# A sum on VectorE replaced by accumulating DMAs in a stencil and adapter kernel

### What is the reference?

```python
Af, Bf = A_grid[None] * f[:, None], B_grid[None] * f[:, None]
gradv_Af  = _grad(Af[:, 0], 1) + _grad(Af[:, 1], 2)
gradvv_Bf = _grad2(Bf[:, 0], 1) + _grad2(Bf[:, 1], 2) + _grad(_grad(Bf[:, 2], 2), 1) + _grad(_grad(Bf[:, 2], 1), 2)
x = maximum(f + (-gradv_Af + gradvv_Bf * 0.5) * dt[:, None, None], 0.0)
hidden = gelu(x @ down_W.T + down_b)
hidden = hidden @ expert_W[id].T + expert_b[id] + domain_emb[id]
y = hidden @ up_W.T + up_b + x
out = (y - mean(y)) * rsqrt(var(y) + eps) * gamma + beta
```

### What does the change do?

U += D is made for all columns of both halves by a DMA from SBUF to SBUF that adds into its destination, issued by GpSimd. GpSimd's Yp product of a half and what follows it now stand behind three waits on VectorE (edges of D, D, U). TensorE no longer transposes D, takes V before U, and waits for the DMA before the first U block of each half.

```diff
@@ GpSimd, products(b, k, h)
                 pool.tensor_tensor(out=Ym[:, h, :, a:a + n], in0=u[:, k, :, lo:lo + n], in1=c_ym[:, :, lo:lo + n], op=ALU.mult)
+
+                pool.wait_ge(s["edges_done"], b * 2 + (h + 1))
+                pool.wait_ge(s["d_done"], b * 2 + (h + 1))
+                pool.wait_ge(s["xp_done"], b * 2 + (h + 1))
                 lo, n = (1, H) if h == 0 else (H + 1, H - 1)
                 last = pool.tensor_tensor(out=Yp[:, h, :, 0:n], in0=u[:, k, :, lo:lo + n], in1=c_yp[:, :, lo:lo + n], op=ALU.mult)
                 if h == 0:
                     pool.wait_ge(s["w_ready"], b * 2 + 1)
                     last = pool.tensor_tensor(out=C[:, h, :, :], in0=f[:, k, :, J], in1=W[:, :, :], op=ALU.mult)
                 last.then_inc(s["y_done"], 1)
+                pool.dma_start(U[:, h, :, :].rearrange("p t j -> p (t j)"), D[:, h, :, :].rearrange("p t j -> p (t j)"),
+                               accum_op=ALU.add).then_inc(u_added[h], 16)
@@ TensorE, stencil(b, k, h)
                     for t in range(T):
-                        add(U[:, h, t, loc], (t - 1) % T, shift_up if t == 0 else ident)
-                    if c:
-                        for t in range(T):
-                            add(D[:, h, t, loc], (t - 1) % T, shift_up if t == 0 else ident)
-
+                        add(V[:, h, t, loc], (t + 1) % T, shift_down if t == T - 1 else ident)
+                    if c % 2 == 0:
+
+                        pe.wait_ge(u_added[h], (b + 1) * 16)
                     for t in range(T):
-                        last = add(V[:, h, t, loc], (t + 1) % T, shift_down if t == T - 1 else ident, stop=(t == T - 1))
+                        last = add(U[:, h, t, loc], (t - 1) % T, shift_up if t == 0 else ident, stop=(t == T - 1))
                     last.then_inc(s["x_ready"], 1)
@@ VectorE, row_terms(b, k, h)
-                if h == 0:
-
-                    dve.wait_ge(s["xp_done"], n + 1)
-                    dve.tensor_tensor(out=U[:, h, :, 0:P], in0=U[:, h, :, 0:P], in1=D[:, h, :, 0:P], op=ALU.add)
```

More of the change, by code:

```diff
@@ L127, in stencil_adapter_kernel @@
         f_in = [sem(f"f_in{k}") for k in range(2)]
+        u_added = [sem(f"u_added{h}") for h in range(2)]
         comb_in = [sem(f"comb_in{k}") for k in range(2)]
```

### What did one profiled run look like?

One profiled execution on the slowest core, in us unless ns is written; L12 is line 12 of the kernel. 1 busy time (PEld: TensorE's weight loads), 2 busy tenths in 40 slices (PEclk: granted clock), 3 DMA queues, 4 the chain that ended last, 5 costly groups with the idle time before them and its releaser, 6 DMA issues. The chain is left out here.

```text
span 748.3 us, 13582 instructions
## 1 busy us (share of the span) xinstructions
PE 653.9 (87%) x4273; PEld 504.2 (67%) x4273; DVE 712.2 (95%) x885; ACT 568.2 (76%) x1069; POOL 517.2 (69%) x493
## 2 busy tenths in 40 slices
PE   2367999999999999999999999999999999999994
PEld 1127777667676776677777776677777766767772
DVE  5967899999999999999999999999999999999975
ACT  3555798777777887777778977777779877777674
POOL 2625777777887777778877777778777777788721
PEclk9988999999999999999999999999999999999998
DMA  7984123323323233233232332232323332323122
GB/s 309 239 267 157 57 99 128 128 74 124 126 98 115 95 126 126 82 114 126 98 122 88 126 126 95 101 126 98 126 88 122 126 108 88 126 110 115 37 119 85
DMA packets 29153, 90.29 MB, mean 121 GB/s; under 512 B 7721, under 2 KB 8272, under 8 KB 24400
## 3 DMA queue, kind: packets, MB, share of 16 engines
q1 hardware_dynamic: 28848, 89.55, 34.2%
q10 hardware_dynamic: 288, 0.52, 0.2%
HBM read 51.74 MB, written 38.31 MB: 120 GB/s over the span
## 5 line engine op out<-in xcount | busy, mean ns | idle before, releaser
L368 ACT ACTIVATE u_ps<-f,dts 128x1024 f32<-128x1024 f32 x64 | 71.5, 1118 | 121.4 <-DVE V L757 121.4
L318 POOL TENSOR_TENSOR var<-squares,one_over_d 128x2 f32<-128x2 f32 x64 | 40.9, 640 | 166.4 <-PE x_ps L532 143.2
L309 POOL TENSOR_TENSOR Yp<-u,c_yp 128x1024 f32<-128x1024 f32 x64 | 153.1, 2391 | 0.0
L307 POOL TENSOR_TENSOR Ym<-u,c_ym 128x1020 f32<-128x1020 f32 x64 | 151.3, 2363 | 0.0
L567 PE MATMUL y_ps<-comb,hT 128*128 128x512 f32 x256 | 131.1, 594 | 0.8 <-ACT hT L473 0.8
L532 PE MATMUL x_ps<-wide,C 128*128 128x128 f32 x512 | 79.4, 277 | 51.0 <-ACT hT L473 47.6
L577 PE MATMUL x_ps<-xT,downT 128*128 128x512 f32 x256 | 115.2, 593 | 0.7 <-ACT xT L449 0.7
L532 PEld LDWEIGHTS x_ps<-wide,C 128*128 128x128 f32 x512 | 60.0, 141 | 75.3 <-ACT hT L473 54.7
L569 PEld LDWEIGHTS y_ps<-wide,xbT 128*128 128x128 f32 x512 | 64.1, 140 | 67.5 <-issue 67.5
L778 DVE SCALAR_TENSOR_TENSOR y_ps<-y_ps,neg_mean,gamma 128x512 f32<-128x512 f32 x128 | 90.2, 751 | 4.0 <-ACT spent L429 3.9
L792 DVE SCALAR_TENSOR_TENSOR g<-y_ps,rstd,beta 128x512 f32<-128x512 f32 x128 | 89.4, 739 | 2.2 <-POOL rstd L322 2.1
(11 more groups left out here) (103 smaller groups left out, 1438.2 us busy)
## 6 DMA issues: line engine op xcount, KB each, us to landing
f<-in_x_dram SPq DMA_DIRECT2D x32, 1024.0 KB, 4.8
out_dram<-g SPq DMA_DIRECT2D x64, 512.0 KB, 2.7
comb<-comb_dram SPq DMA_DIRECT2D x32, 258.0 KB, 2.7
comb_dram<-staged SPq DMA_DIRECT2D x18, 258.0 KB, 2.8
c_xp<-in_L_cond_B_grid_dram SPq DMA_DIRECT2D x1, 1024.0 KB, 4.9
c_xm<-in_L_cond_A_grid_dram SPq DMA_DIRECT2D x1, 1024.0 KB, 6.9
c_yp<-in_L_cond_B_grid_dram SPq DMA_DIRECT2D x1, 1024.0 KB, 9.0
c_ym<-in_L_cond_A_grid_dram SPq DMA_DIRECT2D x1, 1024.0 KB, 11.0
```

The lines of the kernel that those rows point to most:

```text
L307: pool.tensor_tensor(out=Ym[:, h, :, a:a + n], in0=u[:, k, :, lo:lo + n], in1=c_ym[:, :, lo:lo + n], op=ALU.mult)
L309: last = pool.tensor_tensor(out=Yp[:, h, :, 0:n], in0=u[:, k, :, lo:lo + n], in1=c_yp[:, :, lo:lo + n], op=ALU.mult)
```

### How fast was the old version?

| | |
|---|---|
| time, median of 3 runs | 752.17 us (749.31 to 752.56) |
| span of the profiled execution | 748.3 us |
| VectorE (DVE) busy | 712.2 us, 95% |
| TensorE matmul (PE) busy | 653.9 us, 87% |
| ScalarE (ACT) busy | 568.2 us, 76% |
| GpSimd (POOL) busy | 517.2 us, 69% |
| 512 KB store of an output, issue to landing | 2.7 us median, 64 of them |

### What was expected?

The prediction took VectorE to bound the steady state, at 21.30 us a batch. Net +1.8 us in the first half and +0.2 in the second gave +2.0 us over 32 batches, +64 us, about 816, leaned to 820; range 772 to 865.

### Did it help?

Slower: a run takes 7.3% more time than it did.

| | before | changed |
|---|---|---|
| time, median | 752.15 us (4 runs, 749.31 to 752.56) | 805.8 us (4 runs, 801.84 to 807.99) |
| span of the profiled execution | 748.3 us | 800.0 us |
| VectorE busy | 712.2 us, 95% | 698.0 us, 87% |
| GpSimd busy | 517.2 us, 69% | 532.4 us, 67% |
| one batch, mean of batches 4 to 30 | 21.29 us | 23.05 us |

The changed kernel takes 1.073 times as long (95% interval 1.069 to 1.076). The time of the changed kernel's profiled execution was 801.84 us. The last row of the table comes from the trace: the starts of VectorE's first-half Z product in batches 4 and 31, divided by 27 (changed: 130.46 and 752.76 us).

What follows compares the result with a forecast made beforehand.

Steps and rivals of the forecast that it cites:

- First half, +1.8 us: First half of a batch: VectorE waits 2.5 us for rstd behind GpSimd's Yp, C and DMA issue; net +1.8 us.
- The guess of 1 us: GpSimd's queue, first half: issuing the accumulating DMA takes 1 us, an estimate that no profile row gave.
- Second half, +0.2 us: Second half: first half's D gets about 1.0 us back, VectorE's C product is held some 1.2 us; net +0.2 us.
- the lean: Accumulating DMA's landing, at 4 to 6 us, delays TensorE's last terms; for that the forecast leans slightly up to 820 us.
- The way to the other side: Issue costs GpSimd almost nothing, C isn't held: 1.5 us wait against 1.7 saved, -0.2 us a batch, 746 us; faster 0.06.

### Why was the prediction right?

The change was forecast at 820 us in a range of 772 to 865, slower with a chance of 0.89; it measured 805.8 us. The main cause of the outcome is the place of three waits: GpSimd waits for VectorE's D and edges before its Yp product, so that Yp, C and the DMA's issue all stand between VectorE's edges and the rstd that VectorE needs next, and VectorE's own C product meets GpSimd's Yp. With the DMAs kept and only these waits moved to just ahead of the issue, the kernel took 746.8 us in place of 805.8.

**What bounds.** The forecast took VectorE as full and TensorE and GpSimd as not: right. VectorE lost 14 us of busy time in the whole kernel (712.2 to 698.0) and TensorE twelve transposes a batch, and the time rose all the same, because VectorE was made to wait.

**First half, +1.8 us.** The forecast added two GpSimd products, an issue of 1 us and 1.24 us for rstd to 7.0 us, against 5.22 us of VectorE's work before. The trace has 6.96 us from the edges' end (411.98) to the output (418.94), a wait of 2.02 us, and the half longer by 1.81 us. The wait itself was forecast at 2.5 us and is shorter, because taking out the 0.68 us addition shortened VectorE's chain by only 0.38 us. From the start of its u_ps product to the start of V it was 1.73 us (367.01 to 368.74) and is 1.35 us (411.90 to 413.25), with a short gap ahead of V where the addition had stood. This doesn't touch the sum: its term is 7.0 less 5.22 us, however that splits into a wait and a shorter chain.

**The issue.** The guess of 1 us was near: the row is 0.92 us. GpSimd's next instruction, var, the first of three small ones that make rstd, starts 0.65 us after the issue's start, but takes 0.50 us there and 0.19 us in the kernel without the DMAs, so the chain is longer by about 0.96 us. Taking the DMA out altogether, waits left in place, cut the wait for rstd from 2.02 to 1.04 us and the time to 771.1 us. So 35 us go when the DMAs go, and 20 us over the kernel before (750.95 beside these runs) stay with no DMA in the kernel. But the issue costs only where it stands in the chain: with all 64 DMAs kept and the waits moved behind the products, nothing is lost.

**Second half, +0.2 us.** The forecast had two terms: D of the first half would get back the 1.0 us for which GpSimd's C product held it up, and VectorE's C product would be held 1.2 us by the delayed Yp. Both are in the trace: D fell from 2.24 to 1.21 us, C rose from 1.22 to 2.46 us. A third was missing. The small Z product fell from 1.74 to 1.45 us; in both kernels it ends with GpSimd's Ym product (361.19 and 361.16 us before, 407.11 and 407.09 us in the changed one). With it the stretch came to -0.07 us in place of +0.2. These are one effect in three places: the two engines don't run side by side when VectorE reads two tiles in SBUF and GpSimd reads SBUF. The Trainium skill, page "SBUF — State Buffer", section "Who interferes with whom", says that a VectorE instruction with two SBUF inputs contends with a GpSimd instruction that reads SBUF, and that issue order decides who blocks. By that rule, the traces agree: 1.21 us alone, 2.46 us behind a product of GpSimd, and V, which reads PSUM and one SBUF tile, took 1.2 us in all of them. It also held the other way: without the DMA, GpSimd's 0.20 us var took 1.19 us behind VectorE's C.

**The landing.** The forecast put the adding DMA at 4 to 6 us and leaned up by 4 us for it. It lands after 4.8 us, and the lean was a step that missed: with the DMA sent into a tile that nobody reads and TensorE not waiting for it, the kernel took 803.3 us. TensorE's waits for the landing, 62 us between 100 and 700 us, cost at most the 2.5 us between these two times at 23 us a batch. Whether they count at a shorter batch stays open. With rstd of the second half made ahead of the waits, the 2.0 us wait for it was gone and the kernel took 783.0 us, so only 23 us came back of some 63. TensorE's wait for the DMA grew to 76 us over the same stretch there, but the largest new cost on VectorE is its second-half D, held by GpSimd's Ym: 2.86 us in place of 1.27.

**The sum.** Forecast: 2.0 us a batch, 32 batches, 816 us, then 820, which is 68 us over the kernel before. Measured: 1.75 us a batch, or 47.3 us over the 27 batches counted and 53.7 us in the whole kernel. The first half's term was right (1.8 and 1.81 us). The terms that were mis-sized are the second half's, 0.27 us a batch or 8.6 us in 32, for want of the small Z product, and the lean of 4 us for the landing. Together they are 12.6 of the 14 us by which the forecast was too high.

**The way to the other side.** The forecast's way to a faster kernel was an issue that costs almost nothing and a C product that isn't held: 746 us. A cheap issue alone doesn't make it happen: with no issue at all the kernel took 771.1 us, and C was still held (2.48 us). Another place for the waits does: 746.8 us, 0.6% under the kernel before. That this is near the forecast's 746 is chance, as it is a different kernel. Of the 0.68 us addition only 0.29 us a batch remains in the mean (21.29 to 21.00), since the chain shortens by only 0.38 us, VectorE's second-half D is now held (1.43 us in place of 1.22 in a typical batch, against which the small Z product gives back 0.28), and some batches are uneven; what makes them uneven wasn't settled.

How much each of the two halves' waits adds is shown by putting them ahead of Yp in one half only: 761.0 us with the first half's, 771.8 us with the second half's. The sum of the two over 746.8 is 39 us, the change lost 59. Most of the missing 20 us can be read from the first half's edges to the second's and back. Alone, the first half's waits cost 1.99 us a batch there and give 1.37 us back in the stretch after. With the second half's waits in place too they cost 2.17 us (8.67 to 10.84) and give only 1.02 us back (13.22 to 12.20), which is D's; the small Z product, which falls to 0.24 us when they stand alone, stays at 1.45 us. That is 0.53 us a batch, or 17 us in 32 batches.

### What carries over to other kernels?

A wait in an in-order engine delays everything queued behind it, so before moving a wait forward list what stands behind it and who needs that: here it was a 0.7 us instruction of a side engine which the full engine needs once a half. Put a wait right ahead of the instruction that needs it, and add up the chain from the event to the next thing that the bounding engine waits for; here such a sum, 7.0 us, came within 0.1 us of the 6.96 in the trace. Where two engines hold each other up, as VectorE and GpSimd do here (1.21 us alone, 2.46 us behind a GpSimd product), moving a product in time moves the collision too: list every instruction that it will meet at its new place and every one that it leaves, the small ones as well. Here it was a product of 128x4 elements that took 0.24, 1.45 or 1.74 us, according to where GpSimd's Ym stood.

### What did the runs show of the hardware that was not expected?

- An adding DMA from SBUF to SBUF of 512 KB took 4.8 us from issue to landing where a plain store of 512 KB took 2.6 us beside it; the store goes to HBM and is issued by SyncE, so the two differ in more than the addition. The Trainium skill, page "DMA: Bandwidth & Descriptors", section "Anatomy of one DMA — SWDGE (gpsimd) path", fits a GpSimd-issued DMA with 2.0 us plus the bytes at 436 GB/s; an estimate from that page's figures is 3.2 us, and the measured 4.8 us decides. Whether the reading of the destination makes the difference wasn't tried.
- TensorE's granted clock was 0.96 of full speed in the window from 400.00 to 423.04 us of the changed kernel and 1.00 in the window from 400.00 to 423.15 us of the kernel whose DMA went aside, though TensorE was busy 19.16 and 19.25 us of them. The fall is in one place: TensorE stood 2.26 us waiting for the DMA, until 421.28 us, and from 421.5 to 424.5 us the granted clock was 0.50, the 1.2 GHz level; four 128x128 products took 1.06 to 1.12 us just behind the wait, and 0.60 us again from 424.91 us on. The longest waits of TensorE in the other kernel were 1.6 us. It cost nothing that could be seen: 23.05 against 23.15 us a batch.
